# A fused Flamingo block on 8 cores: loads and first rounds reordered, context v deferred, the second cross-attention regrouped, shared expert last

### What is the reference?

```python
# x: (8,100,256), ctx: (8,361,192)
x = x + tanh(g0) * xattn0(layernorm(x), ctx)      # 8 heads of 64, q 256->512, k and v 192->512, softmax over 361
x = x + tanh(f0) * recurrent(layernorm(x))        # scan over the 8 batch elements; c = ft*c + it*gt
                                                  # h = tanh(x_t wo + c_final uo + bo)
x = x + tanh(g1) * xattn1(ctx, layernorm(x), mask)
#   xn = LN(ctx); ln = LN(x); q = ln Wq; kv = concat([xn Wkv, ln Wlkv])
#   4 heads of 64; q and k rms-normed per head, mask over the context's 361 keys, softmax, Wo
x = x + tanh(f1) * moe(layernorm(x))
#   router softmax over 32 experts, top 4, weights normalised; every expert computed, plus a shared one of width 512
#   out = sum_r w_r * down_r(silu(gate_r x) * up_r x) + sdown(silu(sgate x) * sup x)
```

### What does the change do?

At the start the third context and the recurrent weights are issued before the wait for the split of k's weights; ScalarE and VectorE take x's transposes before that split, half of q's weights is split by VectorE rather than GpSimd, and some side jobs of the first rounds change places. v of the last context is projected behind the last gates instead of with k. In the second cross-attention q is projected already transposed and left unnormed: its norm enters as the scale of the exponential and a factor on the maximum; k alone is normed and turned; the scores come in two parts, first the context's 384 columns, then the 100 of the latents; attention times v gives o already turned, two heads in the two halves of a bank; the output product is one per head, and the division by the softmax sum is in its add. In the mixture the shared expert is the last of the 9 groups. All weights of groups 1 to 8 are issued after the last output projection of the first attention.

```diff
...
+        SLOT = [0] + list(range(2, NGROUPS)) + [1]
         def part(g, p):
...
-            return w_raw[g][:, p * PART:(p + 1) * PART]
+            return w_raw[SLOT[g]][:, p * PART:(p + 1) * PART]
...
                 second = [[("k", b, 2), ("gc", b - 2)], [("k", b, 3), ("k", n, 0)], [("q", n, 0), ("gf", b - 1)]]
+            if b == 0:
+                first[1].append(second[1].pop(0))
             second.append([("v", n, 1), ("gi", b - 1), ("ot", b)])
             keys = [key for key in (second if place else first)[c] if 0 <= key[1] < NB and (key[0] not in ("xt", "q") or key[1] % 2 == 0)]
-            if place == 1 and c and b == 2:
-                keys.append(("ct", c - 1))
+            if place == 1 and c < LT and b == 3:
+                keys.append(("ct", c))
             if place == 1 and b == NB - 1:
...
         FIRST0 = [("k", 0, 1), ("v", 0, 0), ("v", 0, 1)]
-        AFTER0 = [("gc", NB - 2), ("wo", NB - 1)] + [("kt", i) for i in range(LT)] + [(n, NB - 1) for n in ("x1", "gf", "gi", "gc")]
+        AFTER0 = [("gc", NB - 2), ("kt", 0), ("kt", 1), ("wo", NB - 1), ("kt", 2)] + [(n, NB - 1) for n in ("x1", "gf", "gi", "gc")]
...
         PB1 = [bank[4], bank[5], bank[6], bank[7]]
-        ZT, OT, YT = [bank[3], bank[0]], [bank[3], bank[4]], [bank[1], bank[3]]
+        ZT, YT = [bank[5], bank[7]], [bank[1], bank[3]]
+        OB1, WB1 = [bank[2], bank[5]], [bank[0], bank[1], bank[3], bank[4]]
...
             def load_group(g):
-                sp.dma_start(w_raw[g][:, :], wmoe[g, :, :]).then_inc(ld_we[g], 16)
+                sp.dma_start(w_raw[SLOT[g]][:, :], wmoe[g, :, :]).then_inc(ld_we[g], 16)
...
+            load_ct(2)
+            sp.dma_start(WF[:, :, :, :], wffn.rearrange("p (g k n) -> p g k n", g=8, k=KD)).then_inc(ld_wf, 16)
             sp.wait_ge(k_split, 2)
             sp.dma_start(raw_k, wo0).then_inc(ld_wo, 16)
-            sp.dma_start(WF[:, :, :, :], wffn.rearrange("p (g k n) -> p g k n", g=8, k=KD)).then_inc(ld_wf, 16)
             sp.dma_start(ctok, chunks(ctx, LT)).then_inc(ld_ctok, 16)
...
             sp.dma_start(mask8[:, :], mask).then_inc(ld_mask, 16)
-            load_ct(2)
...
-            sp.wait_ge(j1, J1.done(("kt", LT - 1)))
-            load_group(1)
             sp.wait_ge(pvd, HEADS0)
             sp.wait_ge(j1, J1.done(("wo", NB - 1)))
-            for g in range(EARLY_GROUPS, NGROUPS):
+            for g in range(1, NGROUPS - 1):
                 load_group(g)
+            sp.wait_ge(j1, J1.done(("kt", LT - 1)))
+            sp.wait_ge(vcd, LT)
+            load_group(NGROUPS - 1)
             sp.wait_ge(summed, SUMS)
...
                     for k, r in ((0, 128), (1, CR)):
-                        m = pe.matmul(dst[:, :], cval[0:r, k, b * 128:(b + 1) * 128], Wctx[0:r, k, :], start=k == 0, stop=k == 1)
+                        m = pe.matmul(dst[:, 0:I1], cval[0:r, k, b * 128:(b + 1) * 128], Wctx[0:r, k, 0:I1], start=k == 0, stop=k == 1)
                 elif name == "kt":
...
                 pe.matmul(hx, xT2o[:, k, :], WF[:, WO_, k, :], start=False, stop=False)
+            def mask_to(h):
+                pe.matmul(SB1[h][0:S, 0:NK1], onesb[:, :], maskb[:, :], start=True, stop=False)
+            def context_values(i):
+                dst = (bank[6], bank[6], bank[4])[i][:, i % 2 * I1:(i % 2 + 1) * I1]
+                for k, r in ((0, 128), (1, CR)):
+                    m = pe.matmul(dst, cval[0:r, k, i * 128:(i + 1) * 128], Wctx[0:r, k, I1:2 * I1], start=k == 0, stop=k == 1)
+                m.then_inc(vcd, 1)
+            pe.wait_ge(mask_set, 3)
+            mask_to(2)
+            mask_to(3)
+            context_values(0)
             pe.wait_ge(celld, NB + 1)
...
             m.then_inc(hx_done, 1)
-            keep_warm(3, bank[6])
+            context_values(1)
+            context_values(2)
+            keep_warm(1, bank[5])
...
             turn_to(ZT, zN).then_inc(ztd, 1)
+            pe.wait_ge(thd, 1)
+            mask_to(0)
+            mask_to(1)
             pe.wait_ge(zt_v, 1)
             pe.wait_ge(zt_a, 1)
+            def of_latents(dst, lo):
+                for k in range(KD):
+                    m = pe.matmul(dst[0:S, 0:I1], zT[:, k, :], Wlat[:, k, lo:lo + I1], start=k == 0, stop=k == KD - 1)
+                return m
...
             pt_wait(HEADS0 - 1)
-            for k in range(KD):
-                m = pe.matmul(bank[4][0:S, :], zT[:, k, :], Wlat[:, k, 0:2 * I1], start=k == 0, stop=k == KD - 1)
-            m.then_inc(qkd, 1)
-            for k in range(KD):
-                m = pe.matmul(bank[5][0:S, 0:I1], zT[:, k, :], Wlat[:, k, 2 * I1:3 * I1], start=k == 0, stop=k == KD - 1)
-            m.then_inc(vd, 1)
-            pe.wait_ge(mask_set, 3)
-            pe.wait_ge(thd, 1)
-            for h in range(H1):
-                pe.matmul(SB1[h][0:S, 0:NK1], onesb[:, :], maskb[:, :], start=True, stop=False)
-            keep_warm(2, bank[6])
+            pe.wait_ge(vc_a, 2)
+            of_latents(bank[4], I1).then_inc(qkd, 1)
+            for i in range(KD):
+                for k in range(KD):
+                    m = pe.matmul(bank[6][:, i * S:(i + 1) * S], Wlat[:, k, i * 128:(i + 1) * 128], zT[:, k, :], start=k == 0, stop=k == KD - 1)
+            m.then_inc(qtd, 1)
+            of_latents(bank[7], 0).then_inc(qkd, 1)
+            def score1(h, lo, n):
+                o = DH * (h % 2)
+                return pe.matmul(SB1[h][0:S, lo:lo + n], qT1[o:o + DH, h // 2, :], kT1[o:o + DH, h // 2, lo:lo + n], start=False, stop=lo > 0)
+            pe.wait_ge(qt_a, 1)
+            score1(0, 0, LP)
+            score1(1, 0, LP)
             pe.wait_ge(qknd, 1)
-            turn_rows(bank[6], qkn[:, 0:I1], KD)
-            turn_rows(bank[7], qkn[:, I1:2 * I1], KD).then_inc(qktd, 1)
-            pe.wait_ge(qt_v, 1)
+            turn_rows(bank[4][:, I1:512], qkn[:, 0:I1], KD).then_inc(qktd, 1)
+            score1(2, 0, LP)
+            score1(3, 0, LP)
             pe.wait_ge(kt_a, 1)
             for h in range(H1):
-                o = DH * (h % 2)
-                pe.matmul(SB1[h][0:S, 0:NK1], qT1[o:o + DH, h // 2, :], kT1[o:o + DH, h // 2, :], start=False, stop=True).then_inc(scored1, 1)
+                score1(h, LP, S).then_inc(scored1, 1)
+            of_latents(bank[5], 2 * I1).then_inc(vd, 1)
             for h in range(H1):
...
                 m.then_inc(ptd1, 1)
-            for h in range(H1):
-                pe.wait_ge(pt1_v if h % 2 else pt1_a, h // 2 + 1)
+            def values1(c):
+                pe.wait_ge(pt1_v, c + 1)
+                pe.wait_ge(pt1_a, c + 1)
                 for i, k in enumerate((128, 128, 128, S)):
-                    m = pe.matmul(bank[2][0:S, h * DH:(h + 1) * DH], PT1[h][0:k, i * S:(i + 1) * S], V1[0:k, i, h * DH:(h + 1) * DH],
-                                  start=i == 0, stop=i == 3)
-            m.then_inc(pvd1, 1)
-            pe.wait_ge(normed1, 1)
-            turn_to(OT, o1).then_inc(otd1, 1)
-            pe.wait_ge(ot_v, 1)
-            pe.wait_ge(ot_a, 1)
-            for k in range(KD):
-                m = pe.matmul(bank[0][0:S, 0:D], o1T[:, k, :], Wo1[:, k, :], start=k == 0, stop=k == KD - 1)
-            m.then_inc(wod1, 1)
+                    for e in range(2):
+                        h = 2 * c + e
+                        m = pe.matmul(OB1[c][e * DH:(e + 1) * DH, 0:S], V1[0:k, i, h * DH:(h + 1) * DH], PT1[h][0:k, i * S:(i + 1) * S],
+                                      start=i == 0, stop=i == 3)
+                        if i == 3:
+                            m.then_inc(pvd1, 1)
+            def out1(c):
+                pe.wait_ge(ot_a, c + 1)
+                for h in (2 * c, 2 * c + 1):
+                    o = DH * (h % 2)
+                    pe.matmul(WB1[h][0:S, 0:D], o1T[o:o + DH, c, :], Wo1[o:o + DH, c, :], start=True, stop=True).then_inc(wod1, 1)
+            values1(0)
+            values1(1)
+            out1(0)
+            out1(1)
             keep_warm(3, bank[6])
...
                 copy(cTs[0][:, s, :, :], cT[:, s, :, :]).then_inc(ct_high, 1)
-            act.wait_ge(ld_ct[0], 16)
-            high(cTs[0][:, 0, :, :], cT[:, 0, :, :])
-            high_half(0, raw_k, 0, ld_wk)
-            high_half(2, raw_q, 0, ld_wq)
...
                     copy(kraw[:, b, :], src[:, 0:I1])
-                    act.activation(ksq[:, b, :], src[:, 0:I1], ACT.Square)
-                    copy(V1[:, b, :], src[:, I1:2 * I1]).then_inc(e1a, 1)
+                    act.activation(ksq[:, b, :], src[:, 0:I1], ACT.Square).then_inc(e1a, 1)
                 elif name == "kt":
...
-            for key in BEFORE0:
+            beside(BEFORE0[0])
+            act.wait_ge(ld_ct[0], 16)
+            high(cTs[0][:, 0, :, :], cT[:, 0, :, :])
+            high_half(0, raw_k, 0, ld_wk)
+            high_half(2, raw_q, 0, ld_wq)
+            for key in BEFORE0[1:]:
                 if key == ("q", 0, 0):
...
+            act.wait_ge(vcd, 2)
```

(122 more changed lines are left out.)

16 lines of the change are left out of this document (4 added, 12 removed).

### What did one profiled run look like?

The page is one execution under the profiler, slowest core; times in us unless marked ns, Lnnn a source line. Parts: engine busy times, 40 slices in busy tenths (PEclk is TensorE's granted clock), DMA queues, the critical chain, the costliest instruction groups (busy, mean ns, idle before and its releaser), DMA issues.

```text
span 315.7 us, 5827 instructions; the slowest of 8 cores (308.3 to 315.7 us)
## 1 busy us (share of the span) xinstructions
PE 289.1 (92%) x2200; PEld 234.6 (74%) x2200; DVE 166.1 (53%) x404; ACT 124.8 (40%) x346; POOL 54.2 (17%) x73
## 2 busy tenths in 40 slices
PE   6988659999987999999999999998898889999995
PEld 2557447888876987987987997758763567999993
DVE  4444745746866556577566544344423515153535
ACT  1555235555454554464555455453321402101010
POOL 2339100300141130022040040026212000000000
PEclk9999978999999999999999999999999859999999
DMA  6808991000001001000000000000199995000000
GB/s 143 276 16 272 310 290 48 2 21 28 0 2 47 4 0 49 2 0 3 0 2 1 3 2 0 2 0 2 50 316 327 338 325 243 1 2 0 0 2 13
DMA packets 5189, 24.81 MB, mean 79 GB/s; under 512 B 821, under 2 KB 1250, under 8 KB 3882
## 3 DMA queue, kind: packets, MB, share of 16 engines
q1 hardware_dynamic: 5162, 24.44, 24.2%
HBM read 24.34 MB, written 0.10 MB: 77 GB/s over the span
## 4 chain that ended last, share of the span: by engine, by line
PE 79%; DVE 7%; DMA 5%; ACT 3%; issue 3%; SPq 1%; POOL 1%; DVEq 0%; ACTq 0%; POOLq 0%
PE bank L785 10%; PE bank L488 7%; PE bank L517 6%; PE bank L571 6%; PE bank L569 6%; PE bank L536 5%; PE bank L489 5%; PE bank L490 5%; DMA cT<-in_ctx_t 5%; PE bank L501 5%; PE bank L795 4%; PE bank L657 3%; PE bank L647 2%; PE bank L755 2%; PE bank L608 2%
## 5 line engine op out<-in xcount | busy, mean ns | idle before, releaser
L841 ACT ACTIVATE P<-bank,nmax 100x361 f32<-100x361 f32 x64 | 35.5, 560 | 46.3 <-DVE nmax L1028 46.3
L364 POOL TENSOR_TENSOR RS<-MV,nhalf 100x1 f32<-100x1 f32 x18 | 10.3, 572 | 178.2 <-DVE MV L989 171.8
L517 PE MATMUL bank<-PTs,v 128*64 128x100 f32 (+1 forms) x384 | 24.1, 261 | 12.4 <-ACT PTs L816 5.5
L785 PEld LDWEIGHTS bank<-yT,w_raw 128*128 128x128 f32 x288 | 33.3, 192 | 0.5
L517 PEld LDWEIGHTS bank<-PTs,v 128*64 128x64 f32 (+1 forms) x384 | 18.1, 139 | 20.9 <-issue 14.1
L785 PE MATMUL bank<-yT,w_raw 128*128 128x100 f32 x288 | 33.3, 275 | 0.0
L1028 DVE TENSOR_REDUCE nmax<-bank 100x1 f32<-100x361 f32 x64 | 31.0, 525 | 4.4 <-PE bank L536 4.4
L996 DVE TENSOR_TENSOR kT0L<-bank,kT0H 128x362 fp32r<-128x362 f32 x32 | 17.1, 534 | 26.8 <-ACT kT0H L816 26.7
L1034 DVE COPY PTs<-bank 128x300 f32<-128x300 f32 x32 | 15.0, 468 | 29.6 <-PE bank L501 29.4
L571 PE MATMUL bank<-cell,WF 128*128 128x100 f32 x168 | 25.6, 275 | 0.0
L569 PE MATMUL bank<-xT,WF 128*128 128x100 f32 x168 | 25.3, 273 | 0.3 <-DVE cell L1094 0.3
(11 more groups left out here) (217 smaller groups left out, 608.2 us busy)
## 6 DMA issues: line engine op xcount, KB each, us to landing
w_raw<-in_wmoe SPq DMA_DIRECT2D x9, 1536.0 KB, 21.7
cT<-in_ctx_t SPq DMA_DIRECT2D x8, 362.0 KB, 4.9
WF<-in_wffn SPq DMA_DIRECT2D x1, 2048.0 KB, 12.0
w_raw<-in_w SPq DMA_DIRECT2D x6, 256.0 KB, 7.1
Wlat<-in_wlat SPq DMA_DIRECT2D x1, 768.0 KB, 13.4
X<-in_x SPq DMA_DIRECT2D x1, 600.0 KB
w_raw<-in_wo SPq DMA_DIRECT2D x1, 512.0 KB, 4.7
Wctx<-in_wctx SPq DMA_DIRECT2D x1, 512.0 KB, 13.5
```

The source lines that it names most:

```text
L517: m = pe.matmul(bank[7][e * DH:(e + 1) * DH, c * S:(c + 1) * S], v0[0:k, b % 2, i, h * DH:(h + 1) * DH], PTs[0:k, e, i * S:(i + 1) * S], s ...
L785: m = pe.matmul(dst[:, e * S:(e + 1) * S], w[:, at:at + 128], yT[:, k, :], start=k == 0, stop=k == KD - 1)
L841: act.activation(P[:, g % 3, 0:L], SBANK[g % AHEAD][0:S, 0:L], ACT.Exp, bias=nmax[:, g:g + 1], accum_out=esum[:, g:g + 1]).then_inc(expd, 1)
```

### How long did it take before?

| | before |
|---|---|
| time, median of 3 runs | 318.99 us |
| profiled execution: time / span of its slowest core | 317.56 us / 315.7 us |
| TensorE matmul busy | 289.1 us (92%) |
| VectorE busy | 166.1 us (53%) |
| ScalarE busy | 124.8 us (40%) |
| GpSimd busy | 54.2 us (17%) |
| HBM read | 24.34 MB |
| chain that ended last | PE 79%, DVE 7%, DMA 5%, ACT 3%, issue 3% |

### Did it help?

New time over old: 0.961, so faster.

The changed kernel takes 305.63 us (median of 4 runs, 304.97 to 307.34) against 319.43 us for the kernel before on the same chip. The ratio is 0.961, with a 95% interval of 0.952 to 0.970: faster, by some 12.5 us. The ratio compares fast runs alone, and 319.43 is the median of four runs of which one was slow (338.72 us), so the two medians lie further apart than 12.5 us.

What follows compares the result with a forecast made beforehand. TensorE was taken to bound most of the span, with exceptions such as start and end; 8.7 + 3.0 + 0.4 + 1.8 + 2.3 + 0.8 + 1.8 = 18.8 us saved, about 300; with small new waits 302 us, range 296 to 309.

Steps and rivals of the forecast that it cites:

- The start: Start of the kernel: earlier loads remove 5.5 us of TensorE idle and some 3.2 us of slow clock, 8.7 us saved.
- v out of the rounds: Projections of the last context: half the columns of six matmuls go and return in holes of the end, 3.0 us saved.
- The two transposes moved ahead of the last output projection: Two transposes move into the hole before the last output projection, 0.4 us saved.
- The norm of k alone: End chain: product of 1.95 us halves, square, sum and norm shrink, POOL's 1.66 us nears 1; about 2.7 us saved.
- The extra multiply behind the maxima: End chain: the extra multiply behind each maximum gives back 0.9 us.
- Attention times v and what follows: End chain: paired half-array matmuls replace 5.21 us, 2.3 saved; one copy replaces o1's norm, transposes and copy, 0.8 saved.
- The output product per head: End chain: the output per head saves on TensorE what its adds cost.
- the worst case: Not faster: half clock from 231 us into the experts, up to 10 us more, and 8.7 kept at the start; about 319 us.
- The tail: Very end: six adds follow the last matmul; with the shared expert last about three, 1.8 us saved.

### Why was the prediction right, and which steps of it were not?

The forecast was 302 us in a range of 296 to 309, and 305.6 was measured: faster, as foreseen, but by 12.5 us where the sum had 18.8. That the total still fell in the range is in part luck: two costs that the sum did not have (1.7 and 1.7 us) and a gain that it did not have (2.5) largely cancelled, and the range was wide enough for the 5.9 us that the start fell short. All stage times here are medians over the eight cores of a profiled execution, where nothing else is said.

**The main cause of the gain.** It has no single source. Nearly half comes from the rounds in which TensorE is hardly ever idle: the projection of the last context's v left them, and rounds 28 to 31 take 16.9 us in place of 19.6 (2.7), and the context's transposes moved from batch element 2, where VectorE's queue is full, to element 3 (27.1 to 24.0 us, against 24.3 to 25.0: 2.5 net). Putting the transposes back alone brought both figures back and took 309.2 us; putting v back alone brought back the 19.6. The earlier loads gave 2.8 (round 4 of 32 begins at 47.7 us in place of 50.5); with the whole start put back the kernel took 308.6 us. The rebuilt end, most of the edit, gained 2.5 ahead of the first maximum, 1.6 behind the exponentials, 1.2 at the very end and 0.7 ahead of the last gates, and lost 1.0, 1.7 and 1.7 elsewhere: only 1.6 net. That makes 9.6 us, where the median end of the last add moved by 11.4; medians of stages need not add up. Between the slowest core before and the slowest after the end also moved by 11.4 us, and there the second cross-attention gave more and the start less than in the medians.

**The start: forecast 8.7 us, measured 2.8. This is the step that failed.** The forecast took the whole idle time of 5.5 us ahead of round 3, plus 3.2 of slow clock behind it, as the price of the late third context. But behind that wait stood another. Before the change, on the slowest core, TensorE fell idle at 37.7 us, and the end of the wait looked like this:

```profile
39.25 0.47 DVE L1034 COPY PTs<-bank 128x300 f32<-128x300 f32 x1
...
42.05 0.81 ACT L816 ACTIVATE cTH<-cT 128x724 fp32r<-128x724 f32 x1 [5.84 <-DMA cT<-in_ctx_t]
42.77 0.40 ACT L816 ACTIVATE PTs<-bank 128x300 f32<-128x300 f32 x1
43.22 1.27 PE L517 MATMUL bank<-PTs,v 128*64 128x100 f32 x12 [5.48 <-ACT PTs L816]
```

TensorE needs two copies, one by ScalarE and one by VectorE. ScalarE's stood in its queue behind the split of the context, which landed at 42.0. VectorE's own queue (two biases, statistics, a norm, then its copy) ended at 39.7. So 2.0 us of the 5.5 would stay, and they did: after the change this queue ends last, and 2.0 us of idle time remain, with a slow clock behind them (0.74 where 0.56 was). The row that named the releaser, that is what ended the wait, showed one wait; the second to last releaser, which stood in VectorE's timeline all along, limits what its removal is worth. Rounds 2 and 3 thus gained 4.6 us (8.8 to 5.9 and 6.9 to 5.2), part of which went elsewhere.

The reordered computing at the start (x's transposes ahead of the split of k's weights, half of q's weights split by VectorE, side jobs that change places) was expected to cost little, and was not priced. It lengthened round 0 from 5.0 to 6.9 us, as it brought VectorE's splits and constants beside GpSimd's wide operations: on the slowest core after the change one such split took 1.39 us and the scaling of one bias 1.83, where 0.42 and 0.35 were measured on the slowest core before. It shortened round 1 from 5.2 to 4.2. With the loads alone new, round 4 came at 47.6 us, much the same: the collision then moved into round 1 on four of the eight cores, where the weights that GpSimd splits landed late. They are issued behind 2 MB of others there; that this is why they were late was not tested. The size of the start's gain is the least certain of these figures, as round 4 began at 46.2 to 48.7 us in the five executions with the new start.

**The transposes of the context, not in the sum at all: 2.5 us.** The prediction did not price this move. It could have been read from the lengths of the elements before the change: 27.1 us for element 2, where the other even elements behind it took 23.9. The same three transposes cost 3.2 us there and 0.7 in element 3 (24.3 to 25.0).

**v out of the rounds: forecast 3.0, measured 2.7, but its holes were not free.** The products went ahead of the last product of the gates in TensorE's queue. On the slowest core that product starts at 227.54 us, and its operand was there at 225.9. From the last gates to the tanh 3.9 us pass where 2.2 did, 1.7 given back. Putting v back took this to 2.6 and cost the 2.7. The two transposes moved ahead of the last output projection, forecast 0.4, go with 0.7 in the stage from round 31 to the last gates (15.2 to 14.5).

**The norm of k alone: forecast 2.7, measured 2.5** from the tanh to the first maximum. The extra multiply behind the maxima: forecast 0.9, measured 1.0 (4.8 in place of 3.8 us from there to attention times v). Both stages fit; no run took either step back alone.

**Attention times v and what follows: forecast 2.3 + 0.8 us, measured 1.6.** The 5.21 us from which the 2.3 were taken stood at half clock on the slowest core:

```profile
core 2: us, PE busy (x) PEld busy (x) DVE busy (x) ACT busy (x) POOL busy (x), PEclk, DMA share, GB/s
250.64:256.00 5.36, 5.36 (x34) 5.17 (x32) 0.66 (x2) 0.33 (x1) 0.00 (x0) 0.53 0.99 337
```

At full clock the same 32 matmuls take 2.96 us and the paired ones 1.72, so 1.2 is what pairing is worth. The term was mis-sized, for most cores, because a duration at 1.2 GHz was set against the change as if the clock were its own. On the slowest core the stretch to the last statistics went from 9.5 to 5.4 us, as the clock fell in both but the new stretch is short: 4.1 us, more than the forecast. Which core is slowest, and whether its clock falls there, differs between executions. The output product per head did not pay for its adds, as forecast it would: the four adds take 2.04 us in place of 0.48, and the product itself 1.13 in place of 1.08 at full clock. With the old attention times v, division and output product the kernel took 307.6 us.

**The clock, told as the worst case only: 1.7 us lost.** Those four adds lengthen the time to the last norm. The three fillers end 0.87 us before it, and on each of the eight cores the first experts then run partly at 1.2 GHz: from the router to the last gate-and-up product 46.3 us in place of 44.6. A fourth filler alone gave 44.6 back, and 303.9 us for the kernel. The prediction put this in its bad case, at up to 10 us; it came, at a sixth of that.

**The tail: forecast 1.8, measured 1.2.** Six adds stood behind the last matmul; now one does. But the matmuls of the last two groups behind the last gate-and-up product, 3.5 us in a row, now end last, where adds did before. This is read from the two timelines; no run took it back.

### What carries over to other kernels?

Before a wait is priced, look for the second to last releaser: the removal gives the time from its end to the end of the wait, not the whole idle time. A duration read on the slowest core may stand at half clock; price the term from a core at full clock, and treat the clock apart: on which cores it falls before the change, and whether the gaps get longer or shorter. Work moved into a hole of a queue that runs in order is free only while it ends before the operand of what stands behind it.

### What did the runs show of the hardware?

A VectorE operation on a 100x256 float32 tile in SBUF took 0.35 us alone and 1.99 and 2.49 us when GpSimd ran a wide operation (1.89 and 2.34 us) over SBUF; it ended within 0.2 us of that operation. The Trainium skill, page "SBUF — State Buffer", section "Who interferes with whom", says that VectorE's two-port modes and GpSimd use one shared pair of ports, and that whoever comes second is blocked for the whole instruction. The two timelines agree with that in their lengths and ends; in which mode the operation ran, no run here shows.

Ahead of the experts the clock fell after gaps that were short: none over 0.9 us, and TensorE busy for 0.69 of the 2 us that end with the router's first product. It fell to 0.50 only later, when the experts already ran without a pause, and each time cost the same 1.7 us in the experts (46.3 us in place of 44.6). It came on 33 of 40 cores with these gaps and on none of 8 where one filler more made the busy time 1.55.

The landing of the first load differs by core and execution: statistics of x began between 4.0 and 8.1 us on the eight cores of the kernel before. In the execution of the changed kernel the first projection of k follows them by 6.6 to 7.8 us on every core.
